# Four PSUM banks instead of one for the projections that open attention

**Trace summary.** The page is one execution under the profiler, slowest core; times in us unless marked ns, Lnnn a source line. Parts: engine busy times, 40 slices in busy tenths (PEclk is TensorE's granted clock), DMA queues, the critical chain, the costliest instruction groups (busy, mean ns, idle before and its releaser), DMA issues. The chain is left out here.

```text
span 3466.4 us, 59142 instructions
## 1 busy us (share of the span) xinstructions
PE 2906.3 (84%) x18981; PEld 1573.0 (45%) x18981; DVE 1771.5 (51%) x4468; ACT 1308.4 (38%) x2731; POOL 947.8 (27%) x711
## 2 busy tenths in 40 slices
PE   4599543479999999999999999999999999654798
PEld 4377433134444444444444444444444444244576
DVE  5555353245555555555554555545555555325553
ACT  2255220134444434444444444444444444202343
POOL 3622110212314223042130421413214123104522
PEclk9999765579999999999999999999999999875899
DMA  5563322133142331423314224143131431444541
GB/s 194 165 172 79 112 97 59 48 108 97 54 111 62 91 95 45 114 62 88 100 40 119 74 72 104 36 119 90 57 105 40 114 96 55 114 164 159 174 114 18
DMA packets 178629, 330.92 MB, mean 95 GB/s; under 512 B 49997, under 2 KB 121225, under 8 KB 171687
## 3 DMA queue, kind: packets, MB, share of 16 engines
q1 hardware_dynamic: 154620, 296.42, 29.0%
q0 software_dynamic: 16768, 25.18, 3.3%
q10 hardware_dynamic: 6955, 5.64, 0.5%
HBM read 174.43 MB, written 65.25 MB: 69 GB/s over the span
## 5 line engine op out<-in xcount | busy, mean ns | idle before, releaser
L1793 ACT ACTIVATE a_prob<-a_psS 128x512 f32<-128x512 f32 (+3 forms) x1536 | 733.6, 490 | 886.0 <-PE a_psS L1878 716.4
L1622 DVE CUSTOM_DVE_ANT_0 a_psM<-a_psM,a_hide 128x128 f32<-128x128 f32 (+3 forms) x1040 | 512.5, 500 | 454.2 <-PE a_psM L1863 445.0
L1898 PE MATMUL a_psO<-a_prob,a_V 128*64 128x512 f32 (+3 forms) x3072 | 597.2, 500 | 0.0
L1625 DVE TENSOR_REDUCE a_parts<-a_psM 128x1 f32<-128x512 f32 x520 | 357.9, 688 | 122.1 <-PE a_psM L1863 116.5
L1863 PE MATMUL a_psM<-a_K,a_Q 96*128 96x512 f16 (+3 forms) x780 | 250.9, 332 | 58.3 <-DMA a_K<-s_kr 16.8
L1358 POOL TENSOR_TENSOR a_o_val<-a_o_val,a_o_inv 128x1024 f32<-128x1024 f32 x48 | 111.5, 2351 | 648.5 <-DMA a_o_inv<-s_inverses 648.5
L1874 PE MATMUL a_psS<-a_Q,a_K 99*128 99x512 f16 (+3 forms) x768 | 254.2, 331 | 21.7 <-DMA a_Q<-a_max_rows 10.8
L1863 PE MATMUL a_psM<-a_KW,a_Q 96*128 96x512 f16 (+3 forms) x780 | 245.6, 332 | 30.3 <-DVE a_parts L1622 21.8
L1898 PEld LDWEIGHTS a_psO<-a_prob,a_V 128*64 128x64 f32 x3072 | 176.8, 135 | 203.3 <-issue 149.9
L1874 PE MATMUL a_psS<-a_Q,a_KW 99*128 99x512 f16 (+3 forms) x768 | 253.0, 329 | 0.0
L1875 PE MATMUL a_psS<-a_Q,a_K 96*128 96x512 f16 (+3 forms) x768 | 252.8, 329 | 0.0
(11 more groups left out here) (305 smaller groups left out, 4811.0 us busy)
## 6 DMA issues: line engine op xcount, KB each, us to landing
a_Q<-a_Qs SPq DMA_DIRECT2D x204, 128.0 KB, 2.7
a_KW<-a_Ws SPq DMA_DIRECT2D x204, 128.0 KB, 2.7
a_o_inv<-s_inverses SPq DMA_DIRECT2D x51, 512.0 KB
a_W<-s_wsplit SPq DMA_DIRECT2D x18, 1024.0 KB, 5.1
a_XB<-s_xt SPq DMA_DIRECT2D x18, 1024.0 KB, 7.0
a_K<-s_kr SPq DMA_DIRECT2D x68, 256.0 KB, 3.1
1w<-in_L_ffn_W SPq DMA_DIRECT2D x16, 1024.0 KB, 7.7
a_o_val<-a_o_raw SPq DMA_DIRECT2D x128, 128.0 KB
```

The source lines that it names most:

```text
L1622: ins = dve.tensor_tensor_reduce(scored, scored, hide[:, BANK - w:BANK], 1.0, -3.0e38, ALU.add, ALU.max, parts[:, k, c, i:i + 1])
L1625: ins = dve.tensor_reduce(parts[:, k, c, i:i + 1], scored, AX, ALU.max)
L1793: act.activation(prob_of(p)[:, k, at - p % PROBS * P:end - p % PROBS * P], tile, ACT.Exp, scale=EXP_SCALE).then_inc(exp_done, 1)
L1898: last = pe.matmul(psO[64 * k:64 * k + 64, a:(c + 1) * BANK], V[:, k, j, p, :], prob_of(p)[:, k, a - p % PROBS * P:(c + 1) * BANK - p % PR ...
```

**Starting point.**

- time, median of 3: 3463.01 us (3460.42 to 3473.11)
- the profiled execution: 3468.19 us, span 3466.4 us
- PE busy: 2906.3 us (84%)
- DVE busy: 1771.5 us (51%)
- ACT busy: 1308.4 us (38%)
- POOL busy: 947.8 us (27%)
- mean granted TensorE clock: 0.922
- first projection of attention starts: 624.34 us
- last join of the first group ends: 691.50 us
- first maximum starts: 701.16 us

**Computes.**

```python
nq = rms(x @ w_cq, g_qnorm)
q = concat(nq @ w_dq_nope, rope(nq @ w_dq_rope))
ckv = rms(x @ w_ckv, g_kvnorm)
k1, v1 = concat(ckv @ w_dk_nope, k_rope), ckv @ w_dv
kw, vw = concat((x @ w_wink)[..., :NOPE], rope((x @ w_wink)[..., NOPE:])), x @ w_winv
ks, vs = rope_part(sel @ w_selk), sel @ w_selv      # sel: the 64 tokens of highest score
out = g[0] * attn(q, k1, v1, causal) + g[1] * attn(q, ks, vs) + g[2] * attn(q, kw, vw, causal)
return out @ w_proj
```

**Change tried.** Projection q of the opening (q from 0) goes to bank q % 4: 0 is psG, 1 to 3 are the banks of psS. TensorE's wait ahead of projection q is for the reader of projection q - 4, in place of q - 1. The MAXROW job after them stays in psG. The loop is not changed: it calls the same helpers with the default bank psG.

```diff
+        def first_bank(q):
+
+            turn = q % (RING + 1)
+            return psS[:, turn - 1, :] if turn and q < FJ - 1 else psG[:, :]
...
-            def split_job(job, copied):
+            def split_job(job, copied, bank=psG):
...
-            def turn_job(job, made, joined):
+            def turn_job(job, made, joined, bank=psG):
 
                 dve.wait_ge(g_mm, made)
                 if job[4] == 0:
                     after(dve, roped, joined)
-                turn(psG[:, :], job[2], job[3], job[4]).then_inc(g_dve, 1)
+                turn(bank[:, :], job[2], job[3], job[4]).then_inc(g_dve, 1)
...
-                    split_job(x, a)
+                    split_job(x, a, first_bank(q - 1))
                 if x[:2] == ("G", "turn"):
-                    turn_job(x, q, ropes_before(x[2], x[3]))
+                    turn_job(x, q, ropes_before(x[2], x[3]), first_bank(q - 1))
...
-            def copy_job(job, q, m, start):
+            def copy_job(job, q, m, start, bank=psG):
...
-                    copy_job(x, q, 0, True)
+                    copy_job(x, q, 0, True, first_bank(q - 1))
...
-            def project(job):
+            def project(job, bank=psG):
...
             pe.wait_ge(w_in, 16 * 6)
-            a = d = done = 0
-            before = None
+            a = d = done = q = 0
+            before, ahead = None, []
             for x in first:
                 if x[0] == "G":
-                    if before is not None:
-                        bank_free(before, a, d)
-                    project(x)
+                    if q > RING:
+                        bank_free(*ahead[q - RING - 1])
+                    project(x, first_bank(q))
+                    q += 1
...
                     a += by_act(x)
                     d += by_dve(x)
                     before = x
+                    ahead.append((x, a, d))
```

More of the change, by code:

```diff
@@ L1584, in split_job @@
                     cols = slice(job[3] * BANK, (job[3] + 1) * BANK)
-                    dve.scalar_tensor_tensor(stage[:, 1, cols], psG[:, :], scale, stage[:, 0, cols],
+                    dve.scalar_tensor_tensor(stage[:, 1, cols], bank[:, :], scale, stage[:, 0, cols],
                                              ALU.mult, ALU.subtract).then_inc(g_dve, 1)
                 else:
-                    turn(psG[:, KEEP:2 * KEEP], "chosen", 0, 0)
-                    turn(psG[:, 2 * KEEP:3 * KEEP], "chosen", 0, 1)
-                    dve.scalar_tensor_tensor(Cs[:, 0, 1, :], psG[:, 0:KEEP], scale, Cs[:, 0, 0, :],
+                    turn(bank[:, KEEP:2 * KEEP], "chosen", 0, 0)
+                    turn(bank[:, 2 * KEEP:3 * KEEP], "chosen", 0, 1)
+                    dve.scalar_tensor_tensor(Cs[:, 0, 1, :], bank[:, 0:KEEP], scale, Cs[:, 0, 0, :],
                                              ALU.mult, ALU.subtract).then_inc(g_dve, 1)
@@ L1712, in copy_job @@
                     i = job[3] * (BANK // P)
-                    act.activation(Vs[:, job[2], i:i + BANK // P, :], psG[:, :].rearrange("p (i d) -> p i d", d=P),
+                    act.activation(Vs[:, job[2], i:i + BANK // P, :], bank[:, :].rearrange("p (i d) -> p i d", d=P),
                                    ACT.Copy, scale=scale).then_inc(g_act, 1)
                 elif kind == "chosen_v":
-                    act.activation(CVs[:, :], psG[:, 0:P], ACT.Copy, scale=scale).then_inc(g_act, 1)
+                    act.activation(CVs[:, :], bank[:, 0:P], ACT.Copy, scale=scale).then_inc(g_act, 1)
                 elif kind == "plain":
@@ L1722, in copy_job @@
                     stage = {"q": Qs[:, 0], "w": Ws[:, 0], "k": Ks[:, :, :]}[job[2]]
-                    act.activation(stage[:, 0, job[3] * BANK:(job[3] + 1) * BANK], psG[:, :], ACT.Copy,
+                    act.activation(stage[:, 0, job[3] * BANK:(job[3] + 1) * BANK], bank[:, :], ACT.Copy,
                                    scale=QSC * scale).then_inc(g_act, 1)
                 elif kind == "chosen_k":
-                    act.activation(Cs[:, 0, 0, :], psG[:, 0:KEEP], ACT.Copy, scale=QSC * scale).then_inc(g_act, 1)
+                    act.activation(Cs[:, 0, 0, :], bank[:, 0:KEEP], ACT.Copy, scale=QSC * scale).then_inc(g_act, 1)
             def join(count, name, c):
@@ L1813, in project @@
                         tile = slice(t * P, (t + 1) * P)
-                        out = psG[:, i * P:(i + 1) * P]
+                        out = bank[:, i * P:(i + 1) * P]
                         if job[2] == LATENT_KEYS:
@@ L1821, in project @@
                     for half in range(HB):
-                        last = three(psG[64 * half:64 * half + KEEP, 0:P], [[SB[:, c, l, :] for l in range(HL)] for c in range(CK)],
+                        last = three(bank[64 * half:64 * half + KEEP, 0:P], [[SB[:, c, l, :] for l in range(HL)] for c in range(CK)],
                                      [[w_selv[:, l, c, :] for l in range(HL)] for c in range(CK)])
@@ L1825, in project @@
                     for y in range(3):
-                        last = three(psG[:, y * KEEP:(y + 1) * KEEP],
+                        last = three(bank[:, y * KEEP:(y + 1) * KEEP],
                                      [[w_sel[:, l, c, y, :] for l in range(HL)] for c in range(CK)],
@@ L1833, in project @@
                     if name == "q":
-                        last = three(psG[:, :], [[w_q[:, l, y, :] for l in range(HL)]], [[NB[0:QL, l, cols] for l in range(HL)]])
+                        last = three(bank[:, :], [[w_q[:, l, y, :] for l in range(HL)]], [[NB[0:QL, l, cols] for l in range(HL)]])
                     elif name == "k":
-                        last = three(psG[:, :], [[w_dk[:, l, :] for l in range(HL)]], [[NB[QL:P, l, cols] for l in range(HL)]])
+                        last = three(bank[:, :], [[w_dk[:, l, :] for l in range(HL)]], [[NB[QL:P, l, cols] for l in range(HL)]])
                     else:
-                        last = three(psG[:, :], [[w_win[:, l, k, y, :] for l in range(HL)] for k in range(CK)],
+                        last = three(bank[:, :], [[w_win[:, l, k, y, :] for l in range(HL)] for k in range(CK)],
                                      [[XB[:, k, l, cols] for l in range(HL)] for k in range(CK)])
```

**Effect.** The edit saved 0.75% of the run time.

The changed kernel takes 3439.69 us (median of 4 runs, 3436.86 to 3442.82) against 3464.94 us for the kernel before (4 runs, 3460.42 to 3473.11): 25.3 us less, ratio 0.9925 with a 95% interval of 0.9903 to 0.9947. The prediction was 3439 us, range 3431 to 3447.

A forecast was written before the change was run, and what follows sets the result against it. The prediction took GpSimd's rope chain as the opening's floor once bank waits close: 14.3 + 3.7 = 18 us, plus 7 us from the clock, makes 25 us, taken as 24 us, giving 3439 us, range 3431 to 3447.

The forecast's parts named there:

- Waits for the bank: Twenty projections ahead of attention's loop: with four banks, 14.3 us of TensorE's waits for the one bank close.
- GpSimd as the floor: Opening's rope cycles: GpSimd's chain, 5.74 us a cycle, then decides, starting 14.3 us earlier and losing 3.7 us of waiting.
- The clock: Opening projections: TensorE without gaps gets the higher clock some 8 us in; about 17 us of matmuls halve, counted as 7.
- The rival, that the clock alone made the gain: Opening, stated with the filled-waits run: clock alone as cause, stretch near 41 us, gain 25 us; no chance given.
- forecast as 18 us: Opening: if the clock stays low, 18 us of gain remain, 14.3 us earlier start plus 3.7 us less waiting.
- The ground that was given for a rise of the clock: Clock rises within 728 to 732 us in the loop's first scores, and at the projections' end after denser work.
- Everything later moved forward: After the last join: the gain lies on the path, everything later merely moves forward, the loop having the same instructions.
- The forecast way to the other side: Attention's loop: earlier start changes how transfers and matmuls meet, sixteen groups lose 2 us each, about 3471 us; slower: 0.02.
- its own sum of 25 us: Whole gain: 18 us from closed waits and GpSimd's lost waiting plus 7 us from the clock; 24 us was taken.

**Why the prediction was right.**

The main cause of the measured 25.3 us (3464.94 to 3439.69 us) is that TensorE no longer waits for its one bank to be emptied after each projection that opens attention, and that, kept busy, it is granted the higher clock; both bring GpSimd's chain of four rope cycles (adding rotary products and joining them) forward: its first full rope starts 17.80 us after the first projection in place of 40.49, and the last join ends at 40.77 us in place of 67.16. The saved 26.4 us have three terms, and the forecast had all three by their mechanism; one was mis-sized.

- **Waits for the bank, forecast 14.3 us.** From the first projection to the end of the second query turn the kernel before took 39.08 us, of which 24.81 us were matmuls; after the change there is no idle time of note between these projections, so that the 14.3 us closed. Two half-versions show where the gain sits, though each also moved the clock: with four banks for the first twelve projections alone the kernel took 3445.94 us (19.3 us less than before), with four banks for the eight turns alone 3458.48 us (6.8 us less).
- **GpSimd as the floor, forecast 3.7 us of its waiting lost and nothing more.** From first full rope to last join it took 26.67 us before and 22.97 us after, four cycles of 5.74 us. With 2.15 us of GpSimd's additions left out in that stretch, it shrank to 20.82 us, so these additions lay on the path to its end. Of each cycle 1.17 us is not GpSimd's work but its wait for ScalarE's high part; whether the next rope could fill it, no run tried.
- **The clock, forecast about 7 us from a rise some 8 us in.** It rose 4 to 8 us in, and the term is 22.69 - 14.27 = 8.4 us (the first full rope's gain less the closed waits). It was mis-sized by 1.4 us. The rows bear it out: the matmuls up to the end of the second query turn (the first of three jobs in the first row here) took about 15.1 us in place of 24.81, and VectorE, which then works without a pause, delivers that turn 1.2 us later behind them than before:

```profile
634.32 2.10 PE L1810 MATMUL a_psS<-a_NB,a_W 96*128 96x512 f16 x9
...
637.03 0.68 DVE L1605 SCALAR_TENSOR_TENSOR a_parts<-a_psS,a_sin 128x512 f32<-128x512 f32 x1
```

That the clock is on the path was shown by raising it ahead of the opening: it then stood at 1.00 from the first projection on, and the last join came at 37.74 us in place of 40.77. The kernel took 3436.18 us, 3.5 us less, which the spread of the runs doesn't settle. With extra matmuls that ended too early to keep the clock up, the last join stayed at 40.89 us. The rival, that the clock alone made the gain, fell: one bank with TensorE's waits filled by extra matmuls took 3453.12 us, 12.1 us less than its runs of before, with the last join at 59.83 us.

The terms don't add like separate gains: GpSimd's 3.7 us go as soon as the rotary turns of the window keys come in time, by the overlap or by the clock. With one bank and filled waits 2.5 of them went, the clock being high only for a part of the turns (from first full rope to last join 24.21 us). What the overlap would give with the clock held at 0.50 (forecast as 18 us) no run shows; every version that closed the waits also raised the clock.

The ground that was given for a rise of the clock, that it rises after denser work, is thin: before its rise at 681 us in the kernel before TensorE had worked 2.74 of each 4.12 us, and at 642.81 us, working 2.74 of 4.16 us, it got no rise.

Everything later moved forward, as forecast, with a small loss: from the last join to the first maximum it took 9.66 us before and 10.00 us after. The forecast way to the other side, the loop losing 2 us in each group, didn't come: from its first score to the output projection's first matmul it took 2333.6 us before and 2329.7 us after. The forecast named 24 us rather than its own sum of 25 us; the sum was the closer one. That the forecast 3439 us lies within 1 us of the measured 3439.69 is luck in part: the gain was 1.3 us larger, and the kernel before, with a fourth run, 1.9 us slower than the 3463.01 us from which it was counted. The times alone would not tell 18 us from 25 (by the interval of the ratio the gain is 18 to 34 us); the timeline does.

The Trainium skill, Perfetto Trace Analysis, section Optimizing Tensor Performance, advises to let independent matmul groups rotate through PSUM banks so that the evacuation of one overlaps the next. The trace agrees: idle times of 0.7 to 1.5 us before nearly every projection went. The same page of the Trainium skill, section Matmul Optimizations, says to use all eight banks. Here two banks gave 18 us and four 25 us, each read against its own runs of the kernel before, with intervals that overlap; in the timeline the last join came at 45.41 and 40.77 us. With four TensorE no longer waited for a bank, and the rest of the way was paced by GpSimd, so that more banks would find nothing to close; no run tried them.

**What to carry to other kernels.**

Where producer and reader alternate on one buffer ahead of a loop, look for buffers that the loop will need only later; they are free depth. Price such a rotation at the clock that it will bring about, not at the one in the profile: at the lower clock two banks hid the waits, at the higher one they did not, and from the first projection to the last join it took 45.41 us against 40.77 with four. Then look for the next chain, here GpSimd's at 5.74 us a cycle, of which 1.17 us is a wait for ScalarE, since it bounds what any further depth can give.

**What the runs showed of the hardware beyond what was expected.**

- Short waits can undo a clock that dense work has raised. With two banks, waits of 0.7 to 0.9 us between projections preceded two falls to 0.50 in mid-opening, the first after a single wait of 0.87 us; with one bank for the eight rotary turns, waits of 1.54 and 1.39 us did. The Trainium skill, TensorE: Matmul & The Clock Gate, section A second HAM failure mode: psum-queue depth-cycling, describes a like case in bf16: short idles between matmul groups that cycle through banks let the clock swing between its two levels. The trace with two banks agrees for fp16; the swing is what two banks lost, together with the waits themselves.
- With extra matmuls ahead of the opening, an idle gap of 4.50 us lost the raised clock, one of 1.38 us kept it.
- The clock does not follow from the instruction stream alone. With one bank for the first twelve projections, as in the kernel before and with the same waits of 1.4 us, the clock was 1.00 from about 641 to 648 us (22 to 28 us after the first projection), where the kernel before had 0.50 until 681 us (57 us after). A part of the spread between executions of one kernel may come from this; that was not measured.
